# Re-laid engine orders and a setup with one bank per weight in a four-layer graph network kernel

**Profiler page.** How to read it: one execution, slowest core, us unless ns; L and a number is a source line. 1 busy time by engine, 2 the same in 40 slices (tenths; PEclk the granted TensorE clock), 3 DMA queues, 4 the chain that set the end, 5 groups by cost and what they waited for, 6 DMA issues and landing times. The chain is left out here.

```text
span 2999.9 us, 65689 instructions
## 1 busy us (share of the span) xinstructions
PE 2829.9 (94%) x21620; PEld 2160.5 (72%) x21620; DVE 2343.8 (78%) x6234; ACT 2271.9 (76%) x5250; POOL 349.1 (12%) x362
## 2 busy tenths in 40 slices
...
GB/s 74 71 72 85 72 85 40 68 77 84 70 84 38 66 77 84 70 84 38 66 77 84 70 84 38 66 77 84 70 84 39 66 77 84 70 84 41 58 64 8
DMA packets 223949, 204.74 MB, mean 68 GB/s; under 512 B 82304, under 2 KB 199296, under 8 KB 223872
## 3 DMA queue, kind: packets, MB, share of 16 engines
...
...
## 5 line engine op out<-in xcount | busy, mean ns | idle before, releaser
L831 ACT ACTIVATE row_scores<-row_scores,rowmin 128x512 f32<-128x512 f32 x1024 | 736.6, 729 | 34.0 <-DVE rowmin L1041 33.6
L1041 DVE CUSTOM_DVE_ANT_0 row_scores<-bank,mask 128x512 f32<-128x512 f32 x1024 | 674.6, 686 | 58.5 <-PE bank L1191 19.3
L1185 PE MATMUL bank<-ident,row_scores 128*128 128x128 f32 x4096 | 552.2, 275 | 4.8 <-DVE z_hi L968 2.8
L1185 PEld LDWEIGHTS bank<-ident,row_scores 128*128 128x128 f32 x4096 | 470.3, 141 | 89.2 <-issue 30.6
L840 ACT COPY attend_probs<-bank 128x512 f32<-128x512 f32 x768 | 420.0, 588 | 8.3 <-PE bank L1185 4.5
L718 POOL TENSOR_TENSOR rstd<-veps,minus_half 128x4 f32<-128x4 f32 x128 | 130.2, 1017 | 2518.3 <-DVE veps L952 2518.3
L1191 PE MATMUL bank<-ks,qs 96*128 96x512 f16 x1024 | 340.7, 382 | 7.1 <-DMA ks<-head_parts 4.0
L779 ACT ACTIVATE hs<-xs,norm_bias,rstd 128x256 f32<-128x256 f32 x384 | 199.0, 591 | 178.3 <-POOL norm_bias L721 178.3
L1279 PE MATMUL bank<-attend_probs,values 128*32 128x128 f32 x8192 | 268.2, 276 | 0.0
L1191 PE MATMUL bank<-wh,back_probs 128*128 128x257 f32 x1024 | 251.1, 389 | 9.9 <-DVE back_probs L984 9.9
L1191 PE MATMUL bank<-w_scored,hT 128*128 128x258 f32 x1024 | 251.5, 389 | 2.8 <-ACT hT L790 1.3
(11 more groups left out here) (105 smaller groups left out, 4544.6 us busy)
## 6 DMA issues: line engine op xcount, KB each, us to landing
...
```

What stands on the lines that cost most here:

```text
L831: nc.scalar.activation(row_scores[:, slot], row_scores[:, slot], ACT.Exp, scale=-1.0, bias=rowmin[:, gr, n:n + 1], accum_out=row_den[:, gr ...
L1041: nc.vector.tensor_tensor_reduce(out=row_scores[:, slot_of(gr, hh, t)], in0=banks[bank_of["scores", gr, hh, t]][:, :], in1=mask[0][:, t], ...
L1185: last = nc.tensor.transpose(bank[:, t * P:(t + 1) * P], src(t), ident[:, :])
```

**Timings so far.**

| | us |
|---|---|
| median of 3 runs (2998.23 to 3002.91) | 3002.12 |
| profiled execution, its own time | 3001.66 |
| its span in the profile | 2999.9 |
| TensorE matmuls busy | 2829.9 (94%) |
| VectorE busy | 2343.8 (78%) |
| ScalarE busy | 2271.9 (76%) |
| GpSimd busy | 349.1 (12%) |

**Reference program.**

```python
h = jnp.maximum(_layernorm(x, axis=-1), 0.0)
x = x + _L0_gnn_ref(h, adj, L0_gnn_W, L0_gnn_a)
...
x = x + _L1_gnn_ref(h, adj, L1_gnn_Wq, L1_gnn_bq, L1_gnn_Wk, L1_gnn_bk, L1_gnn_Wv, L1_gnn_bv, L1_gnn_Wo, L1_gnn_bo)
...
x = x + _L2_gnn_ref(h, adj, L2_gnn_a0, L2_gnn_a1, L2_gnn_a2, L2_gnn_a3)
...
x = x + _L3_gnn_ref(h, adj, L3_gnn_W, L3_gnn_a)
...
# layer 0 (layer 3 is of the same form)
Wh = jnp.einsum('bnd,de->bne', h, W)
f_i = Wh @ a1
f_j = Wh @ a2
e = f_i[:, :, None] + f_j[:, None, :]
e = jax.nn.leaky_relu(e, negative_slope=LEAKY_ALPHA)
e = jnp.where(adj > 0, e, NEG_INF)
alpha = jax.nn.softmax(e, axis=-1)
out = jnp.einsum('bij,bjd->bid', alpha, Wh)
return jax.nn.elu(out)
```

**Change tried.** The lists of all engines begin at another step of the cycle and have some steps exchanged, and the table of banks is new. In the setup each of the five transposed weights gets a bank of its own, one that the first pass uses late; VectorE copies a whole weight at a time. TensorE turns the weights when it comes to the first projection. The weights are awaited in three sets: W0 with its vectors, the five that are transposed, and the vectors of layer 3, whose scores are weighed ahead of the first elu_scale. The load of graph 0's adjacency is issued behind x and the biases.

```diff
--- before.py
+++ after.py
@@ PE_ORDER @@
...
-    (2, "census"), (2, "edge", 2), (2, "edge", 0), (2, "edge", 3), (2, "edge", 1), (2, "edge_rest"), (1, "turn", 1, 0),
-    (1, "turn", 1, 1), (1, "qk", 0), (1, "qk", 1), (1, "qk", 3), (1, "qk", 2), (2, "edge_turn", 2), (2, "edge_turn", 3),
-    (2, "edge_turn", 0), (2, "edge_turn", 1), (1, "v", 1), (2, "edge_gather", 3), (2, "edge_gather", 2),
...
-    (1, "spread", 1), (1, "mix", 1, 2), (1, "mix", 1, 3), (2, "gather", 3, 1), (1, "output", 1), (1, "output", 0),
-    (0, "gather", 0, 0), (0, "gather", 0, 1), (0, "gather", 0, 3), (1, "turn", 2, 1), (1, "turn", 2, 0),
-    (0, "gather", 0, 2),
...
+    (2, "probs_turn", 1, 3, 3), (2, "probs_turn", 1, 1, 3), (2, "spread", 1), (2, "mix", 1, 2), (2, "mix", 1, 3),
+    (3, "gather", 3, 1), (2, "output", 0), (2, "output", 1), (1, "gather", 0, 0), (1, "gather", 0, 1),
+    (1, "gather", 0, 3), (2, "census"), (2, "turn", 2, 1), (2, "turn", 2, 0), (1, "gather", 0, 2), (2, "edge", 2),
+    (2, "edge", 3), (2, "edge", 0), (2, "edge", 1), (1, "turn", 1, 0), (1, "turn", 1, 1), (2, "edge_rest"), (1, "qk", 0),
+    (1, "qk", 1), (1, "qk", 2), (1, "qk", 3), (2, "edge_turn", 1), (2, "edge_turn", 3), (2, "edge_turn", 2),
+    (2, "edge_turn", 0), (1, "v", 1), (2, "edge_gather", 2), (2, "edge_gather", 3), (1, "scores", 0, 2, 0),
+    (1, "scores", 0, 0, 0), (2, "edge_gather", 1), (1, "scores", 0, 1, 0), (1, "scores", 0, 0, 1), (1, "scores", 0, 1, 1),
...
@@ DVE_ORDER @@
-    (1, "weigh", 0, 1), (1, "adj_apply", 0, 1), (3, "result", 1), (1, "adj_apply", 0, 0), (2, "output_add", 1),
-    (2, "stats", 2, 3), (2, "stats", 2, 2), (2, "output_add", 0), (2, "stats", 2, 1), (2, "stats", 2, 0),
-    (2, "moments", 2), (1, "elu_scale", 0), (1, "elu_scale", 1), (1, "elu_merge", 0), (1, "elu_scale", 3),
-    (2, "edge_mask"), (1, "elu_add", 0), (1, "elu_scale", 2), (1, "stats", 1, 1), (2, "count_types"), (1, "stats", 1, 0),
-    (1, "elu_merge", 1), (1, "elu_add", 1), (1, "stats", 1, 2), (1, "stats", 1, 3), (1, "moments", 1),
-    (2, "edge_take", 2), (2, "edge_take", 0), (2, "edge_take", 3), (0, "stats", 0, 1), (2, "edge_take", 1),
...
-    (2, "edge_slope", 1), (1, "lo", 1), (2, "edge_copy_even", 2), (1, "masks"), (2, "edge_copy_even", 0),
...
+    (1, "weigh", 0, 2), (1, "adj_apply", 0, 1), (3, "result", 1), (1, "adj_apply", 0, 2), (2, "output_add", 0),
+    (2, "stats", 2, 0), (2, "stats", 2, 1), (2, "output_add", 1), (2, "stats", 2, 2), (2, "stats", 2, 3),
+    (2, "moments", 2), (1, "elu_scale", 0), (2, "edge_mask"), (1, "elu_scale", 1), (2, "count_types"),
+    (1, "elu_merge", 0), (1, "elu_add", 0), (1, "stats", 1, 1), (1, "elu_scale", 3), (1, "stats", 1, 0),
+    (1, "elu_scale", 2), (1, "masks"), (1, "elu_merge", 1), (1, "elu_add", 1), (1, "stats", 1, 3), (1, "stats", 1, 2),
+    (1, "moments", 1), (2, "edge_take", 2), (2, "edge_take", 3), (2, "edge_take", 0), (2, "edge_take", 1),
...
@@ ACT_ORDER @@
...
-    (3, "edge_scale"), (2, "elu_parts", 3), (2, "elu_parts", 2), (3, "edge_rest"),
...
+    (3, "relu", 2), (2, "elu_parts", 1), (3, "turn_copy", 2, 1), (3, "turn_copy", 2, 0), (3, "edge_scale"),
+    (2, "elu_parts", 3), (2, "elu_parts", 2), (2, "relu", 1), (2, "turn_copy", 1, 0), (2, "turn_copy", 1, 1),
...
 ]
 
 POOL_ORDER = [
-    (3, "rstd", 0), (5, "rstd", 3), (4, "edge_clear"), (3, "convert"), (4, "rstd", 2), (3, "rstd", 1), (3, "add_bias"),
+    (5, "rstd", 2), (5, "edge_clear"), (4, "rstd", 1), (3, "rstd", 0), (4, "add_bias"), (3, "convert"), (5, "rstd", 3),
 ]
 
 SP_ORDER = [
-    (3, "copy_adjT"), (2, "turn_adj"), (1, "load_x"), (2, "part", 0), (2, "stack", 0), (2, "part", 1), (1, "load_adj"),
-    (2, "copy_adjc"), (4, "store"), (2, "stack", 1),
+    (2, "load_x"), (3, "copy_adjc"), (3, "part", 0), (2, "load_adj"), (3, "stack", 0), (3, "part", 1), (3, "stack", 1),
+    (5, "store"), (3, "copy_adjT"), (2, "turn_adj"),
 ]
...
 BANK_TABLE = {
-    "census": {(): 1},
...
+    "census": {(): 7},
...
@@ -367,6 +366,10 @@
         for _, name, *args in PE_ORDER:
             assert fills_bank(name, args) == ((name, *args) in bank_of)
 
+
+        first_fills = [bank_of[name, *args] for stage, name, *args in PE_ORDER if stage == 0 and fills_bank(name, args)]
+        SETUP_BANKS = sorted(range(8), key=lambda bank: first_fills.index(bank) if bank in first_fills else len(first_fills))[3:]
+
         PROLOGUE = STAGES
         LOOP = PROLOGUE
         PASSES = [range(min(n + 1, STAGES)) for n in range(PROLOGUE)] + [range(STAGES)] + [
@@ -389,7 +392,9 @@
             return Done(nc, ctx, order, *key)
 
 
+        first_weights_in = sem("first_weights_in")
         weights_in = sem("weights_in")
+        last_vectors_in = sem("last_vectors_in")
         biases_in = sem("biases_in")
         consts_made = sem("consts_made")
         consts_chain = sem("consts_chain")
@@ -575,7 +580,7 @@
                 last = max(n for n in range(GROUPS * NT) if n % P_SLOTS == tile % P_SLOTS)
             return divmod(last, NT), int(tile < P_SLOTS)
 
-        WEIGHT_DMAS = 5 + 1 + 4
+        FIRST_WEIGHT_DMAS, WEIGHT_DMAS, LAST_VECTOR_DMAS = 3, 5, 2
         BIAS_DMAS = 2 + 2 * GROUPS + EDGE_TYPES * DC
 
         POOL_CONSTS = 1 + 2 + 2
@@ -620,7 +625,6 @@
 
 
             sp.dma_start(x_new[:, :, :], x_nodes[0]).then_inc(x_in.sem, 16)
-            sp.dma_start(adj_in[:, :, :], adj_rows[0]).then_inc(adj_landed.sem, 16)
             bias(bv_bc[:, :], row_to_all(bv, 0, D))
             bias(bo_bc[:, :], row_to_all(bo, 0, D))
             for f, b in enumerate((bq, bk)):
@@ -630,6 +634,9 @@
             for c, a in enumerate((e0, e1, e2, e3)):
                 for k in range(DC):
                     bias(edge_a[:, c, k:k + 1], a[k * P:(k + 1) * P].rearrange("(p o) -> p o", o=1))
+            sp.dma_start(adj_in[:, :, :], adj_rows[0]).then_inc(adj_landed.sem, 16)
+            sp.dma_start(src_bc[:, 1], row_to_all(a3_vec, 0, D)).then_inc(last_vectors_in, 16)
+            sp.dma_start(dst_bc[:, 1], row_to_all(a3_vec, D, D)).then_inc(last_vectors_in, 16)
 
             def one_pass(now):
                 for name, args in now.steps(SP_ORDER):
@@ -702,7 +709,7 @@
                 nc.gpsimd.memset(w[:, :, D + 2:D + 3], 1.0).then_inc(consts_made, 1)
             pool.wait_ge(consts_made, POOL_CONSTS)
             bias_landed = Once(lambda: pool.wait_ge(biases_in, BIAS_DMAS * 16))
-            edge_free = Once(lambda: pool.wait_ge(setup_emptied, 5 * DC))
+            edge_free = Once(lambda: pool.wait_ge(setup_emptied, 5))
 
             def one_pass(now):
                 nonlocal links
@@ -742,16 +749,14 @@
 
         @block.scalar
         def _(act):
-            def weight(dst, src):
-                act.dma_start(dst, src).then_inc(weights_in, 16)
-
-            weight(w0, W0.rearrange("(c p) e -> p c e", p=P))
-            weight(src_bc[:, 0], row_to_all(a0_vec, 0, D))
-            weight(dst_bc[:, 0], row_to_all(a0_vec, D, D))
+            def first_weight(dst, src):
+                act.dma_start(dst, src).then_inc(first_weights_in, 16)
+
+            first_weight(w0, W0.rearrange("(c p) e -> p c e", p=P))
+            first_weight(src_bc[:, 0], row_to_all(a0_vec, 0, D))
+            first_weight(dst_bc[:, 0], row_to_all(a0_vec, D, D))
             for k, w in enumerate((Wq, Wk, Wv, Wo, W3)):
-                weight(raw_weight(k), w.rearrange("(c p) d -> p c d", p=P))
-            weight(src_bc[:, 1], row_to_all(a3_vec, 0, D))
-            weight(dst_bc[:, 1], row_to_all(a3_vec, D, D))
+                act.dma_start(raw_weight(k), w.rearrange("(c p) d -> p c d", p=P)).then_inc(weights_in, 16)
 
             def scale_query_bias():
                 act.wait_ge(biases_in, BIAS_DMAS * 16)
@@ -890,27 +895,31 @@
 
             dve.wait_ge(consts_made, POOL_CONSTS)
 
+            def weigh_scores(gi, w):
+                for c in range(DC):
+                    for which, a in enumerate((dst_bc, src_bc)):
+                        last = nc.vector.tensor_tensor_reduce(out=(elu_pos, elu_exp)[which][:, gi * DC + c], in0=w[:, c],
+                                                              in1=a[:, gi], scale=1.0, scalar=0.0, op0=ALU.mult,
+                                                              op1=ALU.add,
+                                                              accum_out=w_scored[gi][:, c, which:which + 1])
+                last.then_inc(scores_weighed, 1)
+                dve.wait_ge(scores_weighed, gi + 1)
+
             def weights_setup():
-                dve.wait_ge(weights_in, WEIGHT_DMAS * 16)
+                dve.wait_ge(first_weights_in, FIRST_WEIGHT_DMAS * 16)
+                weigh_scores(0, w0)
                 for k, dst in enumerate((wqT, wkT, wvT, woT, w3T)):
-                    for c in range(DC):
-                        n = k * DC + c
-                        dve.wait_ge(setup_filled, n + 1)
-
-                        nc.vector.tensor_scalar(dst[:, c], banks[n % 2][:, 0:D], -QK_SCALE if dst is wqT else 1.0,
```

(181 more changed lines are left out.)

20 lines of the change are left out of this document (15 added, 5 removed), and 16 rows, old and new, of the table BANK_TABLE.

**Effect.** Run time went up by 2.3%.

The changed kernel takes 3067.89 us (median of 4 runs, 3065.38 to 3069.45) against 3000.18 us before (4 runs): ratio 1.0229, 95% interval 1.0214 to 1.0245. It is slower by 67.7 us.

What follows compares the result with a forecast made beforehand. The prediction took TensorE to bound the kernel between its ends, with a wait for data at the start. It summed 6.5 us from the start and 3 us from steady passes to 9.5 us: 2993 us, 8 in 10 between 2983 and 3002.

Steps and rivals of the forecast that it cites:

- the chains through normalization stay: Steady passes: the dependency chains through normalization, ahead of TensorE's turns, were claimed to remain unchanged; no size given.
- the new order gains 0.1 us per graph: Steady passes: the reordered steps shorten TensorE's waits by 0.1 us per graph, 3 us in all.
- the census and the masks ahead of them: Steady passes: the small census moves ahead of layer 2's turn, the masks into a VectorE gap; 0.1 us per graph.
- the first projection at 18.5 to 19.5 us: Start of the kernel: TensorE's projection was to begin at 18.5 to 19.5 us, where it had begun at 25.65.
- the gain at 6 to 7 us: Start of the kernel: the new setup saves 6 to 7 us, entered in the sum as 6.5.
- turning the features ahead of the weights: Start: TensorE turns graph 0's features before the weights, from about 11.9 us, taking 2.0 us.
- The twenty transposes of the weights: Start: twenty weight transposes on TensorE at 0.28 us each, 5.6 us.
- the early passes hand the gain on to the end: Early passes: TensorE waits for each graph 0 result, so the 6 to 7 us gained at the start persist.
- took out of the awaited transfers: Start: 1 MB of adjacency and two vectors no longer belong to the transfers TensorE awaits; part of 6 to 7 us.
- loading it later doesn't bind: Graph 0: adjacency issued at about 11.4 us is ready near 27, before the first mask at 33.
- The masks on VectorE ahead of layer 1's normalization: Rival: masks, 0.68 us per graph, miss VectorE's gap; 0.5 us lost per graph, 16 us, about 3009 us; slower 0.12.
- gain 3 us, as forecast: Steady passes: the new order was counted as gaining 0.1 us per graph, 3 us in all.

**Why the prediction was wrong.**

**The main cause.** The new list of SyncE issues the load of the next graph's adjacency, 1 MB, ahead of the six 128 KB transfers that stack layer 1's queries and keys. These then land after 4.3 to 4.6 us instead of 2.5 to 2.6 us, and TensorE, which had reached the first scores without waiting, waits for them once per graph, 63.4 us in all. Behind some of these waits TensorE's granted clock fell besides, which made its matmuls longer. With that one load put behind the stacking the changed kernel took 3001.4 instead of 3067.9 us; with that one load put ahead of it in the kernel before, the time rose from 2999.6 to 3077.6 us. So the place of one DMA is enough to make the loss, and taking it back undoes it. In parts: the setup gained 10.9 us, the other lists and the banks lost 12.7, and the place of the load lost 66.5, which comes to 68.3 against the measured 67.7.

**The step that failed.** The prediction said of the steady passes that the chains through normalization stay and that the new order gains 0.1 us per graph. It looked at the turns, where the waits of the kernel before were, and at the census and the masks ahead of them; the new list of SyncE, with the load ahead of the stacking, has no term in its sum. A steady pass grew by 2.5 us (89.9 to 92.4 us), of which 1.9 us are the wait for the keys; the rest holds about 0.2 us of the other lists, and the lower granted clock behind some of these waits. This wait had no line in the steady passes of before, because the stacking landed in time; from the waits alone one couldn't see how little room it had. The landing times show it: in the kernel before the last of the six transfers landed at 1513.7 us, and the scores began at 1514.3. A slack of 0.6 us stood against a load that takes 5.8 us to land.

**The start.** The forecast put the first projection at 18.5 to 19.5 us, and it came at 17.1; it put the gain at 6 to 7 us, and the new setup alone, with the old lists, gained 10.9 us. That turning the features ahead of the weights and dropping the handshakes over banks gains at the start was right, and the size was too small. The twenty transposes of the weights took 4.1 us (13.13 to 17.24) and not 5.6. The four projections had no term in the sum, and they followed each other in 3.65 us, where they had been spread from 25.65 to about 32.8 us. That the early passes hand the gain on to the end was right. The 1 MB of adjacency, which the forecast took out of the awaited transfers, had not been among those that the semaphore of the weights counts; it had only been under way beside them.

**The adjacency of graph 0.** It was forecast that loading it later doesn't bind, and it didn't: VectorE applied the first mask at 27.53 us right behind the step ahead of it, without a wait.

**The rival that was named.** The masks on VectorE ahead of layer 1's normalization were the strongest way to a slower time, by 16 us. They cost nothing there: TensorE waits 0.79 us ahead of the turn of layer 1 in the old pass and in the new one. The main loss came from SyncE's list, which no rival named.

**The other lists.** Apart from that load the new lists and the new table of banks don't gain 3 us, as forecast, but lose about 12.7 us against the old ones with the same setup. That the chains through normalization stay was wrong at layer 2: TensorE's wait ahead of its turn grew from 0.68 to 0.98 us per graph. In the trace GpSimd's rstd took 1.45 instead of 1.02 us there, whenever VectorE made the mask of the edge types at the same time, which the new list puts right behind layer 2's statistics. No run moved that mask alone, so this cause is read from the trace and not shown by an experiment.
